# A transformer-layer kernel: the ramp before its first exponentials is rebuilt on every engine

**Profiler page.** How to read it: one execution, slowest core, us unless ns; L and a number is a source line. 1 busy time by engine, 2 the same in 40 slices (tenths; PEclk the granted TensorE clock), 3 DMA queues, 4 the chain that set the end, 5 groups by cost and what they waited for, 6 DMA issues and landing times.

```text
span 174.9 us, 3778 instructions
## 1 busy us (share of the span) xinstructions
PE 146.7 (84%) x1246; PEld 91.3 (52%) x1246; DVE 130.4 (75%) x326; ACT 115.2 (66%) x281; POOL 110.3 (63%) x152
## 2 busy tenths in 40 slices
PE   5757827298897949999999999999999999999780
PEld 1414411196555636666666766666656656566330
DVE  2878869145887988886959797888879898897134
ACT  3134991006886839797877979797957777577760
POOL 7929993069795778999778796967554224041340
PEclk9969995559999999999999999999999999999997
DMA  2841598994759192759593959687695955110101
GB/s 63 237 166 55 146 247 220 227 260 131 168 168 207 26 222 61 165 143 190 137 213 93 238 120 214 126 188 154 155 198 143 176 112 103 35 32 0 38 25 35
DMA packets 28725, 24.64 MB, mean 141 GB/s; under 512 B 3546, under 2 KB 25314, under 8 KB 28706
## 3 DMA queue, kind: packets, MB, share of 16 engines
q1 hardware_dynamic: 28064, 24.39, 60.5%
q10 hardware_dynamic: 610, 0.01, 0.2%
q0 software_dynamic: 32, 0.00, 0.0%
HBM read 15.87 MB, written 8.39 MB: 139 GB/s over the span
## 4 chain that ended last, share of the span: by engine, by line
POOL 36%; issue 29%; DMA 13%; DVE 10%; SPq 6%; PE 3%; ACT 2%; POOLq 1%; ACTq 0%; DVEq 0%
POOL z L342 7%; POOL rest L353 6%; POOL result L370 6%; POOL summed L379 5%; POOL normed L362 5%; DMA parts_dram<-parts 4%; DMA ids_col<-in_L_ffn_ids_dram 3%; POOL parts L355 3%; DMA stack<-parts_dram 3%; DVE nmax L675 3%; POOL parts L357 2%; SPq L255 2%; SPq L214 2%; DVE bn L584 2%; DMA x_flat<-in_L_attn_x_dram 2%
## 5 line engine op out<-in xcount | busy, mean ns | idle before, releaser
L675 DVE TENSOR_REDUCE nmax<-max_ps 128x2 f32<-128x512 f32 x128 | 81.9, 674 | 19.1 <-PE max_ps L840 18.9
L480 ACT ACTIVATE probs<-exp_ps 128x512 f32<-128x512 f32 x122 | 69.4, 593 | 23.4 <-PE exp_ps L862 21.8
L840 PE MATMUL max_ps<-stack 96*128 96x256 bf16 x256 | 50.9, 282 | 13.8 <-DMA stack<-parts_dram 7.2
L862 PE MATMUL exp_ps<-stack 98*128 98x256 bf16 x244 | 46.5, 272 | 1.8 <-DMA stack<-nmax_low 1.8
L840 PEld LDWEIGHTS max_ps<-stack 96*128 96x128 bf16 x256 | 19.3, 98 | 40.0 <-DVE nmax L675 14.0
L362 POOL TENSOR_TENSOR normed<-att,rden 128x256 f32<-128x256 f32 x15 | 9.3, 621 | 40.2 <-DVE rden L733 40.2
L884 PE MATMUL out_ps<-probs,values 128*32 128x256 f32 x496 | 33.2, 385 | 0.0
L342 POOL TENSOR_SCALAR z<-x_flat,mean_var,rstd 128x128 f32<-128x128 f32 x28 | 23.1, 833 | 9.0 <-DVE rstd L606 8.9
L862 PEld LDWEIGHTS exp_ps<-stack 98*128 98x128 bf16 x244 | 23.0, 98 | 7.6 <-DMA stack<-nmax_low 2.6
L726 DVE STREAM_TRANSPOSE att<-out_ps 128x512 f32<-128x512 f32 x15 | 10.8, 717 | 12.0 <-PE out_ps L884 12.0
L884 PEld LDWEIGHTS out_ps<-probs,values 128*32 128x32 f32 x496 | 13.0, 109 | 11.8 <-issue 3.6
(11 more groups left out here) (103 smaller groups left out, 152.4 us busy)
## 6 DMA issues: line engine op xcount, KB each, us to landing
parts_dram<-parts SPq DMA_DIRECT2D x16, 384.0 KB, 5.0
stack<-parts_dram SPq DMA_DIRECT2D x15, 384.0 KB, 4.8
stack<-parts_dram SPq DMA_DIRECT2D x15, 256.0 KB, 5.2
stack<-parts_dram SPq DMA_DIRECT2D x17, 128.0 KB, 5.4
out_dram<-result SPq DMA_DIRECT2D x15, 128.0 KB, 5.0
x_flat<-in_L_attn_x_dram SPq DMA_DIRECT2D x1, 768.0 KB, 7.1
x_flat<-in_L_attn_x_dram SPq DMA_DIRECT2D x1, 640.0 KB, 7.0
x_flat<-in_L_attn_x_dram SPq DMA_DIRECT2D x2, 256.0 KB, 3.1
```

The lines of the kernel that those rows point to most:

```text
L480: nc.scalar.activation(probs[:, u, :, :], shifted_bank(n * H + u)[:, :, :], ACT.Exp, scale=SCALE)\
L675: nc.vector.tensor_reduce(nmax[:, n % 2, u * TT:(u + 1) * TT], max_ps[u % 2][:, :, :], AX.X, ALU.max, negate=True).then_inc(max_done, 1)
L840: last = nc.tensor.matmul(max_ps[u % 2][:, t, :], stack[0:STACK, s, 0, u, t * P:(t + 1) * P], stack[0:STACK, s, 1, u, :], start=True, stop ...
L862: last = nc.tensor.matmul(shifted_bank(m)[:, t, :], stack[:, s, 1, u, t * P:(t + 1) * P], stack[:, s, 0, u, :], start=True, stop=True)
```

**Old kernel.**

| | before |
|---|---|
| time, median of 3 | 178.66 us (176.68 to 179.03) |
| profiled execution | 176.82 us, span 174.9 us |
| TensorE busy | 146.7 us (84%) |
| VectorE busy | 130.4 us (75%) |
| ScalarE busy | 115.2 us (66%) |
| GpSimd busy | 110.3 us (63%) |
| first maximum (VectorE reads `max_ps`) | 25.19 us after the span's start |
| first score for an exponential (`exp_ps`) | 44.93 us |

**Reference program.**

```python
xn = layernorm(x)                                       # x: 16 x 256 x 128, f32
xa = layernorm(xn) * gamma + beta
q, k, v = heads(xa @ Wq + bq), heads(xa @ Wk + bk), heads(xa @ Wv + bv)   # 8 heads; dk 16, dv 128
p = softmax(q @ k.T / sqrt(16))                         # 256 x 256 for each batch and head
att = (p @ v).reshape(S, B, D, H).sum(-1).reshape(B, S, D)
ffn = einsum('k,kod,bsd->bso', weights, W[ids], xn) + einsum('k,ko->o', weights, b[ids])  # 8 of 32 adapters
out = x + att + ffn
```

**Change tried.** Adapters' indices are loaded first, and the adapters are issued before the rest of the tokens, two of them from ScalarE's queue. The stack's rows of ones come by one DMA, not by five memsets. Batch 0 is split by VectorE straight from the projection's PSUM bank, and its six parts are stored in three DMAs, each as soon as its pair exists; batch 1 is split by GpSimd. Tokens' statistics come in five groups, not four; small steps of the reciprocal roots lie in PSUM, and the last two groups' roots are iterated on GpSimd. Wv is summed over heads by eight accumulating matmuls. The lead of the projections falls from 6 to 5 batches, and 12 heads, not 14, are scored before the loop, which then scores five for every four exponentials until the lead is 14 again. `write_rows(0)` stands ahead of the stores of batches 3 and 4. Scaling of Wq and Wk by gamma and several small operands move from VectorE to ScalarE. The diff, cut to its core:

```diff
-LEAD_PROJ, LEAD_VALUES = 6, 1
-LEAD_SCORES = 14
-STACKS, SCRATCHES, TOKENS, VALUES, PARTS = 5, 8, 9, 6, 4
-EARLY_Z, EARLY_SPLIT, EARLY_QK = 2, 2, 4
+LEAD_PROJ, LEAD_VALUES = 5, 1
+FIRST_SCORES, LEAD_SCORES = 12, 14
+STACKS, SCRATCHES, TOKENS, VALUES, PARTS = 5, 8, 8, 6, 4
+EARLY_Z, EARLY_SPLIT, EARLY_QK = (0, 1, 3, 4), 1, 4
...
+        rstd_ps = exp_ps[0][:, 1, 0:NT]
+        bits_ps = exp_ps[0][:, 1, NT:NT + ROOTS].rearrange("p (a n) -> p a n", a=2)
+        rest_ps = exp_ps[1]
+        wv_ps = exp_ps[1][:, 0, 0:H * G]
...
-        STATS = [(0, TT), (TT, 5 * TT), (5 * TT, 10 * TT), (10 * TT, NT)]
+        STATS = [(0, TT), (TT, 3 * TT), (3 * TT, 7 * TT), (7 * TT, 10 * TT), (10 * TT, NT)]
+        ROOT_GROUPS = 3
...
+        def scores_before(t):
+            return min(B * H, t + 1 + LEAD_SCORES, FIRST_SCORES + 5 * (t + 1) // 4)
...
         def load_adapters(engine, lo, hi):
-            engine.wait_ge(ids_loaded, 32)
+            engine.wait_ge(which_loaded, 16)
...
-                split_done(sp, n, 3)
-                sp.dma_start(scratch[n % SCRATCHES].rearrange("r (p s) -> p r s", p=P), parts[:, n % PARTS, :, :])\
-                  .then_inc(parts_stored[n % PARTS], 16)
+                made, kept = parts[:, n % PARTS, :, :], scratch[n % SCRATCHES].rearrange("r (p s) -> p r s", p=P)
+                if n == 0:
+                    sp.wait_ge(qk_in_sbuf, 2)
+                    sp.dma_start(kept[:, 2:4, :], made[:, 2:4, :]).then_inc(first_stored, 16)
+                    split_done(sp, n, 2)
+                    sp.dma_start(kept[:, 1:5:3, :], made[:, 1:5:3, :]).then_inc(first_stored, 16)
+                    split_done(sp, n, 3)
+                    sp.dma_start(kept[:, 0:6:5, :], made[:, 0:6:5, :]).then_inc(parts_stored[0], 16)
+                else:
+                    split_done(sp, n, 3)
+                    sp.dma_start(kept, made).then_inc(parts_stored[n % PARTS], 16)
...
+            load_tokens(0)
+            sp.dma_start(wq_sb[:, :], Wq).then_inc(qk_loaded, 16)
+            sp.dma_start(wk_sb[:, :], Wk).then_inc(qk_loaded, 16)
+            load_tokens(1)
+            load_tokens(2)
             sp.dma_start(wv_sb[:, :], Wv).then_inc(wv_loaded, 16)
             load_adapters(sp, 0, 6)
+            load_tokens(3)
             write_parts(0)
-            load_adapters(sp, 6, K)
+            sp.wait_ge(ones_set, 1)
+            sp.dma_start(stack[STACK:ROWS, :, 1, :, :].rearrange("r s h n -> r s (h n)"), ones_bf[:, :])\
+              .then_inc(ones_rows, 16)
             read_stack(0)
             write_parts(1)
             write_parts(2)
             read_stack(1)
-            load_tokens(4, 20, 32)
+            read_stack(2)
+            write_rows(0)
             write_parts(3)
-            read_stack(2)
+            load_tokens(4)
+            read_stack(3)
             write_parts(4)
-            write_rows(0)
-            read_stack(3)
-            write_parts(5)
             for i in range(0, B + 1):
-                write_rows(i + 1)
+                if i + 1 < B:
+                    write_rows(i + 1)
                 read_stack(i + STACKS - 1)
                 store(i - 1)
                 write_parts(i + LEAD_PROJ)
...
+            pool.wait_ge(z_early, TT)
+            diagonals()
+            pool.wait_ge(ids_loaded, 16)
+            pool.indirect_dma_start(bsel[:, :], None, b, bass.IndirectOffsetOnAxis(ap=ids_col[:, 0:1], axis=0))\
+                .then_inc(abias_loaded, 16)
+            pool.wait_ge(z_early, 2 * TT)
+            normalize(2)
+            split(1)
             split(2)
+            normalize(5)
+            normalize(6)
             split(3)
...
+            output_bias()
             split(4)
...
+            variances(3)
+            reciprocal_roots(3)
             for i in range(0, B + 1):
+                if i == 3:
+                    variances(4)
+                split(i + LEAD_PROJ)
                 divide(i - 1)
...
                 add_tokens(i)
...
+                if i == 3:
+                    reciprocal_roots(4)
                 normalize(i + LEAD_PROJ + 2)
...
+                low, middle, high = parts[:, n, 0:6:5, :], parts[:, n, 1:5:3, :], parts[:, n, 2:4, :]
+                dve.wait_ge(qk_in_sbuf, 2 * n + 2)
+                for side in range(2):
+                    nc.vector.scalar_tensor_tensor(rest_ps[:, side, :], qk_bank(n)[:, side, :], bias_qk[:, side:side + 1],
+                                                   parts[:, n, 2 + side, :], ALU.add, ALU.subtract).then_inc(split_early, 1)
+                dve.wait_ge(split_early, 4 * n + 2)
+                nc.vector.tensor_copy(middle, rest_ps[:, :, :]).then_inc(split_early, 1)
+                dve.wait_ge(split_early, 4 * n + 3)
+                nc.vector.tensor_tensor(low, rest_ps[:, :, :], middle, ALU.subtract).then_inc(split_early, 1)
...
+            tile_statistics(*STATS[0])
             variances(0)
             deviations(0)
             normalize(0)
+            dve.wait_ge(bias_loaded, 32)
             bias_in_order_of_heads()
...
             dve.wait_ge(x_loaded[1], 16)
...
+            tile_sums(*STATS[1])
             biases()
...
+            tile_means(*STATS[1])
             variances(1)
             deviations(1)
             normalize(1)
             split(0)
             value_biases()
+            dve.wait_ge(x_loaded[2], 16)
+            tile_statistics(*STATS[2])
+            variances(2)
+            deviations(2)
+            normalize(3)
+            normalize(4)
+            ratios()
             dve.wait_ge(x_loaded[3], 16)
...
+            tile_sums(*STATS[3])
+            for m in range(H):
+                maximum(m)
             maxima_low(0)
...
+            tile_means(*STATS[3])
+            variances(3)
+            seeds(3)
+            for m in range(H, FIRST_SCORES):
+                maximum(m)
             for i in range(0, B + 1):
...
+                for u in range(H):
+                    for m in ahead(i * H + u):
+                        maximum(m)
+                    for n in last_scored(i * H + u - 2):
+                        maxima_low(n)
+                    if u == 1:
+                        attended(i - 1)
+                        denominators(i - 1)
+                    if (i, u) == (0, 4):
+                        mixture(0)
+                    if u == (4 if i else 6):
+                        mixture(i + LEAD_VALUES)
...
+            def value_weights():
+                pe.wait_ge(wv_loaded, 16)
+                split_done(pe, 0, 3)
+                for j in range(H):
+                    last = nc.tensor.matmul(wv_ps, ident[:, :], wv_sb[:, :].rearrange("p (n j) -> p j n", j=H)[:, j, :],
+                                            start=(j == 0), stop=(j == H - 1))
+                last.then_inc(wv_in_psum, 1)
...
+            keep_warm(7)
             bias_in_order_of_heads()
...
             transposes(0)
             biases()
+            keep_warm(1)
             queries_keys(0)
             keep_warm(4)
             transposes(1)
             transposes(2)
             keep_warm(1)
             queries_keys(2)
+            keep_warm(2)
+            mixing()
+            value_weights()
+            keep_warm(3)
+            score(0)
+            score(1)
             transposes(3)
...
+            score(2)
+            score(3)
+            transposes(4)
+            score(4)
             queries_keys(3)
...
+            score(5)
+            mixed_biases()
+            score(6)
             queries_keys(4)
...
+            score(7)
             maxima(0)
...
+            values_adapters(0)
+            score(8)
             transposes(5)
...
+            for m in range(9, FIRST_SCORES):
+                score(m)
             for i in range(0, B + 1):
...
+                for u in range(H):
+                    for m in ahead(i * H + u):
+                        score(m)
+                    for n in last_scored(i * H + u - 2):
+                        maxima(n)
+                    turn(i, u)
+                    if u == 0:
+                        queries_keys(i + LEAD_PROJ)
+                    if u == 1:
+                        product(i - 1, 1)
+                    if u == (3 if i else 5):
+                        values_adapters(i + LEAD_VALUES)
+                    if u == 5:
+                        transposes(i + LEAD_PROJ + 1)
+                    if u == 6:
+                        product(i, 0)
```

More of the change, by code:

```diff
@@ L167, in z_done @@
         def z_done(engine, n):
-            if n < EARLY_Z:
-                engine.wait_ge(z_early, TT * (n + 1))
+            early = sum(m <= n for m in EARLY_Z)
+            if n in EARLY_Z:
+                engine.wait_ge(z_early, TT * early)
             else:
-                engine.wait_ge(z_late, TT * (n + 1 - EARLY_Z))
+                engine.wait_ge(z_late, TT * (n + 1 - early))
         def split_done(engine, n, step):
-            if n < 0:
-                return
             if n < EARLY_SPLIT:
```

(162 more changed lines are left out.)

328 lines of the change are left out of this document (132 added, 196 removed).

**After the run.** Faster: a run takes 3.4% less time than it did.

| | time, us | ratio to before, 95% interval |
|---|---|---|
| before | 178.41 median (176.68 to 179.03, 4 runs) | 1 |
| changed | 170.95 median (170.77 to 171.85, 4 runs) | 0.966 (0.960 to 0.972) |

The changed kernel is faster by 3.4% by the ratio, which is 6.1 us of 178.41; the medians lie 7.5 us apart. Its profiled execution took 170.94 us with a span of 169.1, against 176.82 and 174.9 before.

A forecast was written before the change was run, and what follows sets the result against it. The prediction took a chain of waits through SyncE's queue, then a loop at its own pace, as the bound. Gains of 4.3, 4.6 and 3 us made 12; 178.7 - 12 + 4 gave about 170.5 us, between 165 and 176.

The forecast's parts named there:

- The earlier start of the first exponential score: In the ramp: the first score for an exponential comes near 33 us instead of 44.93, 12 us earlier.
- a chain of waits through SyncE's queue: Ramp: this chain delays the first exponential score to 44.93 us; three stretches of it shorten, 12 us in all.
- The sum's three terms: Ramp: gains of 4.3 us for batch 0's store, 4.6 for its maxima's transposition, 3 for its rows.
- Batch 0 stored earlier: Ramp's front: indices first and an earlier split bring batch 0's last store from 17.79 to near 13.5 us: 4.3 us.
- Transposition of batch 0's maxima ahead of batch 1's first score: Behind batch 0's maxima, ended at 30.73 us: the low half, made at 35.29, no longer waits for that score: 4.6 us.
- Rows no longer behind the store of batch 4: SyncE's queue: rows stop waiting for that store, issued at 41.36; up to 6.1 us, 3 counted for batch 2's read.
- Given back in the loop: Loop, PE full: two heads fewer scored ahead, one batch fewer projected, a second GpSimd root pass cost 4 us.
- The base and the sum: Whole kernel: 178.7 us, less 12 in the ramp, plus 4 in the loop, gives about 170.5 us.
- The other side: First loop batches: GpSimd delivers splits too late, the gain is eaten, time near 180 us; chance of slower 0.06.

**Why the prediction was nearly right in the time, and where its steps missed.**

The main cause of the faster time is the order of what follows batch 0's maxima. Two chains must end before the first exponential score: the flight of the maxima's rows through SyncE's queue, and the scores that PE's program has ahead of that one, with VectorE's roots and the mixing of the adapters in front of them. In the kernel before with SyncE's order alone changed (batch 0's rows ahead of the stores of batches 3 and 4) the ratio was 0.998 (0.987 to 1.010); with PE's and VectorE's order alone (batch 0's maxima transposed ahead of batch 1's first score, the mixing ahead of all scores, the third group's roots ahead of the first maximum) it was 1.001 (0.992 to 1.010); with both it was 0.971 (0.962 to 0.981), or 0.977 by the median of all four executions. The whole change gave 0.966 (0.960 to 0.972). In the changed kernel, with the rows alone put back behind the stores of batches 3 and 4, the time rose from 170.95 to 179.71 us. How much of the earlier start the two orders make is less clear than their share of the time: with both, the first exponential score came at 41.78 us in the one execution traced, against 44.93 before and 36.50 in the changed kernel, and that execution, at 176.96 us, was the slowest of its four.

The forecast of 170.5 us (165 to 176) was met by 170.95, in part by luck. The earlier start of the first exponential score was forecast as 12 us, and 4 us were to be given back in the loop; 8.43 and 2.7 were measured. The 8.43 us add up along the chain of waits, from the two traces:

| stretch | before | after | change |
|---|---|---|---|
| start to first maximum | 25.19 | 25.57 | +0.38 |
| batch 0's maxima | 5.54 | 6.59 | +1.05 |
| last maximum to the low half made | 4.75 | 0.95 | -3.80 |
| low half to its row's issue | 7.40 | 0.36 | -7.04 |
| issue to first exponential score | 2.05 | 3.03 | +0.98 |
| sum | 44.93 | 36.50 | -8.43 |

- **What bounds the ramp: "a chain of waits through SyncE's queue". This step failed, as it names one of two chains.** In the kernel before the rows land at 44.89 us and the last score that PE's program has ahead of the first exponential one ends at 44.58. The sum's three terms (an earlier store of batch 0, an earlier transposition of its maxima, rows freed from the stores) were each taken as gains of their own, but with SyncE's order alone changed the rows left 8.15 us earlier and the time did not move. The sum came near because the change moves both chains. In the changed kernel they end together again: the last score ahead of the first exponential one ends at 36.45 us, and the rows land at 36.46.
- **Batch 0 stored earlier, 4.3 us. This term failed.** The last store was issued 3.21 us earlier and the stack read 2.9 us earlier, but PE was busy with the mixing and with the sum of Wv until 24.59 us, and VectorE with statistics until 23.96, and the first maximum came 0.38 us later than before. With one of Wv's eight summands it came at 22.73 us, so the forecast had costed the move of that sum to PE at nothing. What the term would bring was not resolved: the first exponential score was then 1.26 us earlier, and the time, 170.48 us (169.12 to 171.46), is not shown to differ.
- **Transposition of batch 0's maxima ahead of batch 1's first score, 4.6 us.** Right in kind, a little too large: 3.80 us.
- **Rows no longer behind the store of batch 4, 3 us counted of up to 6.1.** Mis-sized: 7.04 us by the trace, of which a longer flight took 0.98 back. The forecast had also charged the read of batch 2's stack, which in the changed kernel was issued by 27.4 us, well before the rows were made.
- **Given back in the loop, 4 us.** Right in kind, too large. From the first exponential score to batch 0's transposition on VectorE the changed kernel takes 13.41 us, before 11.54: 1.87 given back, with four heads of batch 1 still to be scored in that turn, where it was two. The next four batches take 35.14 against 34.69 us: 0.45. One later batch takes 7.95 us where it had taken 7.38 (116.87 to 124.82, against 122.98 to 130.36), since with the projections one batch less ahead one more turn of the loop has a projection in it: 0.57. The last turns give 0.19 back to the change. 8.43 - 1.87 - 0.45 - 0.57 + 0.19 = 5.73 us, the shift of the last such transposition (166.69 to 160.96); the spans differ by 5.8.
- **The base and the sum.** The sum started from 178.7 us, a median of executions that reach from 176.68 to 179.03; the traced one took 176.82. As written, 178.7 - 12 + 4 is 170.7, not 170.5. By the ratio the gain is 6.1 us, by the medians 7.5, not the 8.2 of the forecast. That the time agreed to half a microsecond is luck: against the traces the store's term was 5.7 us too hopeful (a gain of 4.3 where 1.43 were lost), and the rows' term, counted 3.1 us too low, the 1.3 us too many given back, and a base 1.9 us above the traced execution made up for it.
- **The other side: GpSimd with more splits and two root passes starves the loop, near 180 us.** Not seen, but not empty: from 73.57 to 77.62 us the second root pass lies on the changed kernel's chain of waits, and the first batches take 8.6 to 9.0 us each before they settle at 7.95.

What the rest of the rebuild brings in time (0.971, or 0.977 by the median of all four, to 0.966) is not resolved by these runs. Two parts of it show in the traces. Batch 1's stack is read from 24.24 us in the changed kernel, and no score waits for it; with both orders alone changed it was read from 28.22, and batch 1's scores waited for it until 34.89. The other part is a stall. In the kernel before, and in it with both orders changed, six tiles' statistics and the seeds of the roots stand in one piece between two maxima on VectorE, and PE waits 2.26 us for them. The timeline with both orders changed:

```profile
61.24 0.61 PE L840 MATMUL max_ps<-stack 96*128 96x256 bf16 x2 [2.26 <-DVE nmax L675]
```

In that execution the granted clock was 0.50 from 62 to 66 us, batch 1 took 12.93 us from one VectorE transposition to the next, and the whole 176.96 us. In the traced execution of the kernel before the clock stayed at 1.00 there, batch 1 took 10.38 us, and the whole 176.82: the start that was 3.15 us earlier was used up by then. The changed kernel makes four tiles' statistics at a time, none of its matmuls waits over 0.9 us for VectorE from 54 to 70 us, and its four executions lie within 1.1 us of each other. That the spread of the executions comes from this stall was not tried by itself.

**What to carry to other kernels.**

Before costing a reorder, look for every chain that ends at the same instruction: where two end within a fraction of a microsecond, moving either alone can be worth nothing (0.998 and 1.001 here), and a test of one part alone will wrongly acquit it. A small transfer that gates a pipeline belongs ahead of the bulk in its queue, in program order and in time; count from issue to landing, not to issue. When work moves to an idle engine, check what that engine must do next and when, since "idle" here was the time in which the first scores were due.

**What the runs showed of the hardware.**

- **The flight of a 4 KB transfer is no constant.** The low row of the maxima landed 2.00 us after its issue in the kernel before, 2.99 in the changed one, 5.06 in the changed one with the rows put behind the stores, and 7.38 in the kernel before with PE's and VectorE's order changed. The two long flights have bulk in front of them in SyncE's queue: two stores of 384 KB, a load and reads of 768 KB each, issued in the 9 us before. The Trainium skill says in "DMA: Bandwidth & Descriptors", section "Queues, rings and completion order", that on each DMA engine descriptors are consumed in ring order; these two flights, 5.06 and 7.38 us, agree with it. What is in front does not explain all: the 2.00 us had a store of 384 KB issued 1.52 us ahead of the row, the 2.99 us no bulk issued in the 5 us before it.
- **PE's granted clock, and what PE did.** From 25 to 35 us PE was busy 4.95 of 10 us in the kernel before and the clock was 0.53, near the lower of its two levels (1.2 and 2.4 GHz); in the changed kernel, with the mixing and Wv's sum ahead and projections between the scores, PE was busy 7.85 of 10 us and the clock stayed at 1.00. The Trainium skill describes this in "TensorE: Matmul & The Clock Gate", section "What's actually happening": the throttled state is the default, and activity releases it; the traces agree. The 16 matmuls of the mixing took 3.31 us in the kernel before, at a granted clock of 0.57 in that stretch, and 1.95 us at 1.00 in the changed one. What the clock alone is worth in the time was not isolated. Executions at nearly equal mean clocks speak against it as the main cause: two of the kernel before with both orders changed took 171.69 and 173.17 us at 0.953 and 0.952, and one of the kernel before as it was took 177.15 us at 0.951.
